# A four-direction scan kernel on one NeuronCore: rows freed by one copy and split later, and half products in the last states

## The chip, the cores and the metric

The kernel runs on one core of a Trainium2 chip. The metric is the device time of one execution in microseconds (us), the median of several runs.

## The reference, cut to what matters

Four images of 384 channels by 32 x 32 pixels (1024 positions) pass through two layers. The first is a group norm and a selective scan in four directions, with a layer norm, a GELU and a residual. The second is causal attention and a mixture of four experts. What the change touches is the scan:

```python
x_dbl = jnp.einsum('bkdl,kcd->bkcl', xs, x_proj_weight)
dts, Bs, Cs = (x_dbl[:, :, :R], x_dbl[:, :, R:R + N], x_dbl[:, :, R + N:])
...
def step(h, inp):
    dtt, ut, bt, ct = inp
    dA = jnp.exp(dtt[..., None] * A)
    h = h * dA + (dtt * ut)[..., None] * bt[:, :, None, :]
    y = jnp.einsum('bkdn,bkn->bkd', h, ct)
    return (h, y)
```

Here N is 16 states and R is 12. Per image and direction, a projection of the input gives 12 + 16 + 16 rows of 1024 numbers: R rows for the step sizes dt, N rows of B and N rows of C. Each state n needs B's row n and C's row n spread over all channels.

## The kernel before, in words

The work is cut into 4 images, 4 **steps** k per image (the directions) and 16 **states** n per step. The 384 channels are 3 tiles j of 128 partitions. Below, "state 6 of step 1" means k = 1 and n = 6, with n counted from 0. All loops are unrolled, and each engine has its program in the order written in the code. Semaphores tie them.

For one state the engines do this (the function names are those of the code):

- **ACT** computes the decay exp(dt * A) of a tile into PSUM banks 0 and 1 (`decay`, L626). There is one such place, so the decay of tile j+1 waits for the scan of tile j.
- **PE** spreads a B row over the 128 partitions, by a matmul of the row with a selector, in two halves of 512 columns for images 1 to 3 (`b_half`, L1293). It writes PSUM bank 2, the **row bank**, which holds one half at a time. The next row matmul waits until the last content is read.
- **DVE** multiplies the row bank with dt * u (`inputs`, L949, 128x1536), which frees the bank. It then scans each tile (`scan`, L964) and, where `halves` allows, multiplies the first 512 columns of one or two tiles by a C row in the row bank (`outputs`, L975, with `c_half` on PE, L1298).
- **POOL** multiplies the rest of each tile by the C row, which a DMA has spread in SBUF (`product`, L503), and adds it to the sum (`total`, L519). DVE's scan of a tile in the next state waits for that tile's `total`.

DVE's order in a state is: scan 0, first half of the next state's inputs, scan 1, outputs, scan 2, second half of the inputs. `halves` gives POOL's work on two half tiles to DVE from state 4 of step 1 on and on one half tile before that, but on none in state 15, in states 6 and 7 and in two states of step 2.

During states 6 to 10 the rows of the **next** step are made. In states 6 and 7 (`rows_at`) PE's `make_rows` (L1238) puts 512 columns of the 128 projected rows into the row bank. ACT's `copy_rows` copies them twice: in float32 to `xd` (L597) and in bfloat16 to `bcs` (L598). DVE's `split_half` (L929), which stands after scan 2, subtracts the bfloat16 copy from the row bank into `rest`, and only this subtraction frees the bank. Then PE can fill the next B half, and DVE's `inputs` behind it can go on. In state 8, `split_middle` on ACT (L606) and `split_rest` on DVE (L935), and in state 9 `split_last` on ACT (L610) make the second and third bfloat16 parts of the rows. PE's selector adds up the three parts, so that the spread row is as exact as float32.

Images 1 to 3 have the previous image's layer norm, attention and experts placed between the scan's instructions (`side`, `experts` and `third`): steps 0 and the start of 1 carry the norms and the attention, the rest of steps 1 to 3 the experts (on PE L1464 and L1482, on ACT L753, on DVE L1104 and L1110). Image 0 runs alone, with other banks and orders. After image 3 its norms, attention and experts run alone.

On PE the order is fixed: in a state `slot` issues B half 0, a third of the side work, what `between` gives (rows, sums or a C half), the second third, B half 1, and the last third. A row matmul that waits for its bank holds up all the matmuls behind it.

Of the kernel before, what the change touches and what calls it, by code (L numbers as in the profile page):

```python
# [41 lines left out]
def build(nc, x, xpw, dtw, chan, wqkv, gate_w, gate_b, b1, b2, wpk, gmat, lower, out):  # L42
    with ExitStack() as ctx:
# [98 lines left out]
        first_full = sem("first_image_rows_full")  # L142
        first_free = sem("first_image_rows_split")
# [58 lines left out]
        USES = 3 * (N - 1) + NH  # L202
# [52 lines left out]
        def b_use(kk, n, s):  # L255

            if isinstance(kk, int) and kk < K:
                return first_uses["b", kk, n, s]
            return kk * USES + (LATER_USES + (3 * (n - 1) + 2 * s + NH if n else s))

        def x_use(kk, n):
            if isinstance(kk, int) and kk < K:
                return first_uses["x", kk, n]
            return kk * USES + (LATER_USES + (3 * n + 1 + NH))

        def dt_use(kk, j, s):
            return kk * (CT * NH) + (j * NH + s)

        def rows_use(b, k, s):
            return 2 + s if first_of_all(b, k) else x_use(b * K + (k - 1), ROW_N + s)  # L270

        def sums_use(b, stat):
            return stat if is_int(b, 0) else x_use(b * K + (GN_K - K), SUM_N + stat)

        def from_first(b, k):

            return 0 < b * K + k <= K

        def first_use(b, k, s):
            return (b * K + k - 1) * NH + s  # L280
# [265 lines left out]
        def _(act):  # L546
# [99 lines left out]
            def first_window(b, k, n):  # L646
# [13 lines left out]
                if n == DT_N:  # L660
                    split_middle(*after)
# [995 lines left out]
```

## Time and profile before

| | us |
|---|---|
| median of 3 runs (4385.1 to 4387.33) | 4386.78 |
| the profiled execution | 4386.51 |
| its span, from the first to the last instruction | 4384.7 |

In the profile, L12 is line 12 of the kernel. "Idle before" is the time that an engine stood still ahead of an instruction, and the name behind the arrow is what it is thought to have waited for. Releasers are inferred, and "remote" or "another core" stands where none was found. The granted clock is the share of full speed that TensorE was allowed. DVE's `scan` is TENSOR_TENSOR_SCAN in the trace and SCALAR_TENSOR_TENSOR in the lists of order.

### The profile page before, as it was taken

Reading aid. Unit: us, or ns where it says so; the run is one execution under the profiler, and the core shown is the slowest. Engines: PE = TensorE matmul, PEld = TensorE weight load, DVE = VectorE, ACT = ScalarE, POOL = GpSimd, SP = SyncE. Lnnn points to the kernel's source line nnn. Section 1 sums busy time; section 2 is a strip of 40 time slices with the busy share of each in tenths; the row PEclk is TensorE's granted clock in tenths of the full one; section 3 lists DMA queues with packets and bytes.
Section 4 is the critical chain, followed back from the end, with each engine's and each line's share of the span. In section 5 each row is a group of like instructions: output and inputs, shape, how many; then the busy total and the mean of one; then the engine's idle time right before and its main releaser. Section 6 shows DMA issues by size and latency. Waiting matters only on the chain.

```text
span 4384.7 us, 26784 instructions
## 1 busy us (share of the span) xinstructions
PE 3491.1 (80%) x9118; PEld 1639.4 (37%) x9228; DVE 3284.9 (75%) x2095; ACT 1996.2 (46%) x2071; POOL 3077.2 (70%) x1422
## 2 busy tenths in 40 slices
PE   5655666477898989476898998486998986989999
PEld 2222222145443433155343333254343432644443
DVE  5999899889788988889788889898898885110000
ACT  2433334344565656344656555444656554111111
POOL 3888788789788988798888888798899885000000
PEclk8777777678899999688999999687999998989999
DMA  2111111111232223111232232111232221012222
GB/s 82 51 47 44 48 43 60 48 34 56 78 103 96 99 96 104 54 39 56 92 101 94 96 111 81 55 40 72 96 104 90 98 96 61 22 43 72 79 72 72
DMA packets 79408, 316.22 MB, mean 72 GB/s; under 512 B 9244, under 2 KB 16284, under 8 KB 79272
## 3 DMA queue, kind: packets, MB, share of 16 engines
q1 hardware_dynamic: 79272, 314.51, 21.2%
q8 instruction: 73, 1.20, 0.1%
q14 instruction: 63, 0.52, 0.0%
HBM read 306.55 MB, written 7.93 MB: 72 GB/s over the span
## 4 chain that ended last, share of the span: by engine, by line
PE 32%; DVE 28%; ACT 16%; POOL 12%; issue 11%; another core or an unknown queue 0%; DMA 0%; SPq 0%; POOLq 0%; DVEq 0%; ACTq 0%
DVE h L964 17%; PE ps L1464 11%; PE ps L1482 9%; POOL h L503 6%; POOL acc L519 6%; ACT ps L626 6%; DVE dbu L949 5%; ACT L626 3%; PE ps L1198 3%; ACT hid L753 2%; PE ps L1327 2%; ACT L753 2%; PE ps L1380 1%; PE ps L1359 1%; DVE dtu L940 1%
## 5 line engine op out<-in xcount | busy, mean ns | idle before, releaser
L503 POOL TENSOR_TENSOR h<-h,cbc 128x1024 f32<-128x1024 f32 (+1 forms) x768 | 1572.8, 2052 | 519.3 <-DVE h L964 517.4
L964 DVE TENSOR_TENSOR_SCAN h<-ps,dbu 128x1024 f32<-128x1024 f32 x768 | 1756.1, 2287 | 185.7 <-ACT ps L626 155.9
L519 POOL TENSOR_TENSOR acc<-acc,h 128x1024 f32<-128x1024 f32 x620 | 1472.3, 2388 | 78.1 <-ACT acc L565 27.8
L626 ACT ACTIVATE ps<-dt,ch 128x1024 f32<-128x1024 f32 x768 | 858.7, 1118 | 1451.6 <-DVE h L964 1448.9
L1482 PE MATMUL ps<-hid,ring 128*128 128x512 f32 x2304 | 1081.6, 612 | 18.0 <-DVE tmp L929 9.4
L1464 PE MATMUL ps<-xln,ring 128*128 128x512 f32 x2304 | 1055.1, 603 | 27.6 <-ACT dt L616 24.1
L949 DVE TENSOR_TENSOR dbu<-dtu,ps 128x1536 f32<-128x1536 f32 (+2 forms) x576 | 897.9, 1559 | 157.5 <-PE ps L1293 127.5
L1464 PEld LDWEIGHTS ps<-xln,ring 128*128 128x128 f32 x2304 | 445.6, 194 | 568.5 <-issue 526.4
L1482 PEld LDWEIGHTS ps<-hid,ring 128*128 128x128 f32 x2304 | 447.8, 196 | 541.9 <-issue 512.1
L753 ACT ACTIVATE hid<-ps,b_sb 128x512 f32<-128x512 f32 x384 | 256.4, 686 | 454.0 <-PE ps L1464 452.3
L1293 PE MATMUL ps<-bcs,sel 128*128 128x512 bf16 (+2 forms) x503 | 196.1, 390 | 305.5 <-DVE dbu L949 222.4
L1327 PE MATMUL ps<-h,ident 128*128 128x512 f32 x512 | 352.5, 829 | 102.5 <-POOL h L503 102.5
L1104 DVE SCALAR_TENSOR_TENSOR ps<-ps,b_sb,gbc 128x512 f32<-128x512 f32 x96 | 66.1, 749 | 484.4 <-PE ps L1482 484.4
L1293 PEld LDWEIGHTS ps<-bcs,sel 128*128 128x128 bf16 x576 | 59.9, 104 | 539.2 <-DVE dbu L949 308.9
L626 ACT ACT_TABLE_LOAD x184 | 236.1, 1283 | 25.4 <-DVE h L964 22.1
L753 ACT ACT_TABLE_LOAD x145 | 186.0, 1283 | 103.7 <-PE ps L1464 101.3
L1327 PEld LDWEIGHTS ps<-h,ident 128*128 128x128 f32 x512 | 128.6, 270 | 256.1 <-POOL h L503 131.8
L975 DVE TENSOR_TENSOR h<-h,ps 128x1024 f32<-128x1024 f32 (+1 forms) x154 | 160.2, 1040 | 30.1 <-PE ps L1298 19.8
L1380 PE MATMUL ps<-pt,spare 128*128 128x128 f32 x864 | 125.1, 312 | 57.7 <-ACT gbc L715 31.4
L1380 PEld LDWEIGHTS ps<-pt,spare 128*128 128x128 f32 x864 | 119.7, 225 | 65.4 <-issue 65.4
L1298 PE MATMUL ps<-bcs,sel 128*128 128x512 bf16 x117 | 49.3, 422 | 118.0 <-DVE dbu L949 117.7
L1246 PE MATMUL ps<-xd,small 12*128 12x512 f32 x192 | 115.0, 715 | 27.2 <-DVE dbu L949 25.3
(127 smaller groups left out, 2183.8 us busy)
## 6 DMA issues: line engine op xcount, KB each, us to landing
ring<-in_wpk SPq DMA_DIRECT2D x192, 768.0 KB, 4.2
cbc<-c_rows SPq DMA_DIRECT2D x256, 512.0 KB, 3.7
spare<-in_x SPq DMA_DIRECT2D x7, 1536.0 KB, 7.9
out<-x SPq DMA_DIRECT2D x4, 1536.0 KB, 6.2
ring<-qk_rows SPq DMA_DIRECT2D x4, 576.0 KB, 5.9
ring<-in_wqkv SPq DMA_DIRECT2D x4, 576.0 KB, 7.0
tmp<-in_gmat SPq DMA_DIRECT2D x4, 448.0 KB, 3.5
u<-in_x SPq DMA_DIRECT2D x1, 1536.0 KB, 8.0
```

Source lines behind the costliest of these rows:

```text
L503: pool.tensor_tensor(h[:, j, first:], h[:, j, first:], cbc[:, n % 2, first:], ALU.mult).then_inc(hc_done, 1)
L519: pool.tensor_tensor(acc[:, j, :], so_far[:, j, :], h[:, j, :], ALU.add).then_inc(acc_done, count)
L626: act.activation(banks(DA, 2), dt[:, k % 2, j, :], ACT.Exp, scale=nega[:, j, n + k * N:n + k * N + 1]).then_inc(da_done, 1)
L753: act.activation(hid[:, p % 2, s, :], banks(PH + s), ACT.Gelu, bias=b1_sb[:, col:col + 1]).then_inc(gelu_done, 1)
L949: dve.tensor_tensor(dbu[:, n % 2, :, a:z], dtu[:, :, a:z], tiles(banks(RB)[:, 0:z - a], z - a), ALU.mult).then_inc(row_free, 1)
L964: dve.tensor_tensor_scan(rev(h[:, j, :], k), rev(banks(DA, 2), k), rev(dbu[:, n % 2, j, :], k), 0.0, ALU.mult, ALU.add).then_inc(scan_done, 1)
L975: dve.tensor_tensor(t, t, banks(RB).unsqueeze(1).broadcast_to([P, j, HALF]), ALU.mult).then_inc(row_free, 1)
L1293: pe.matmul(banks(RB)[:, 0:z - a], one_row(n), bcs[:, k % 2, a:z], start=True, stop=True).then_inc(row_full, 1)
L1327: mm = pe.matmul(banks(PH + j * NH + s), ident[:], h[:, j, s * HALF:(s + 1) * HALF], start=False, stop=last)
L1380: mm = pe.matmul(banks(PO)[:, o * P:(o + 1) * P], vv[:, s, o * P:(o + 1) * P], pt[:, s * P:(s + 1) * P], start=(s == 0), stop=(s == i))
L1464: mm = pe.matmul(banks(PH + s), w1[:, c, s * P:(s + 1) * P], xln[:, c, chunk * HALF:(chunk + 1) * HALF], start=(c == 0), stop=(c == CT - 1))
L1482: mm = pe.matmul(banks(PY + o), w2[:, s, o * P:(o + 1) * P], hid[:, p % 2, s, :], start=(p == 0 and s == 0), stop=(p == PAIRS - 1 and s == 1))
```

## The change

The bookkeeping of the row bank's uses is rewritten: one function, `count_uses`, walks through the whole program and numbers the uses of the row bank and of bank 7, and `may_fill`, `filled` and `emptied` give the semaphore values. Image 0 keeps its order. Three things change in the work:

1. **Rows, 11 of the 15 later steps** (all rows made while images 1 to 3 are scanned: after steps 0 to 2 of each, and after step 3 of images 1 and 2). `copy_rows` makes one copy, to `xd`, and this frees the row bank. `split_half` is gone there. In state 8 a new `split_first` on ACT copies all of `xd` to `bcs`, and a new `split_first` on DVE subtracts `bcs` from `xd`, 128x1024, both in SBUF. `split_middle` and `split_rest` move to state 9, `split_last` to state 10. The step-size matmuls wait for the copy and not for the split.
2. **State 15 of each step of images 1 to 3** (12 states) gets half products: one half tile in step 0, two in steps 1 to 3. That is 21 half tiles that go from POOL to DVE.
3. **The order in state 15**: PE fills the C row first, and the next step's B half 0 moves from the head of the state behind the second third of the side work. It fills after DVE's `outputs`.

```diff
@@ halves
-            if is_int(b, 0) or n == N - 1 or rows_at(b, k, n) is not None or sums_at(b, k, n) is not None:
+            if b == 0 or rows_at(b, k, n) is not None or sums_at(b, k, n) is not None:
                 return 0
             return 2 if k * N + n >= SIDE else 1
...
@@ scalar: copy_rows
-                act.activation(xd[:, part], rows, ACT.Copy)
+                if kk > K:
+                    act.activation(xd[:, part], rows, ACT.Copy).then_inc(emptied(use)[0], 1)
+                    return
+                act.activation(xd[:, part], rows, ACT.Copy)
                 act.activation(bcs[:, k % 2, part], rows, ACT.Copy).then_inc(split_step, 1)
+            def split_first(b, k):
+                act.wait_ge(*emptied(("rows", b, k, NH - 1)))
+                act.activation(bcs[:, k % 2, :], xd[:], ACT.Copy).then_inc(split_step, 1)
...
@@ scalar: first_window
                 if n == DT_N:
+                    split_first(*after)
+                if n == DT_N + 1:
                     split_middle(*after)
-                if n == DT_N + 1:
+                if n == DT_N + 2:
                     split_last(*after)
...
@@ vector
+            def split_first(b, k):
+                dve.wait_ge(split_step, (b * K + k) * SPLIT_STEPS + 1)
+                dve.tensor_tensor(rest[:], xd[:], bcs[:, k % 2, :], ALU.subtract).then_inc(split_step, 1)
...
@@ vector: slot
-                if after and n == (DT_N + 1 if is_int(b, 0) else DT_N):
+                if after and n == DT_N and b:
+                    split_first(*after)
+                if after and n == DT_N + 1:
                     split_rest(*after)
...
                 scan(b, k, n, 2)
-                if new_rows is not None and not first:
-                    split_half(*after, new_rows)
...
@@ tensor: step_half
-                    pe.wait_ge(split_step, (b * K + k) * SPLIT_STEPS + 2)
+                    if b * K + k > K:
+                        pe.wait_ge(*emptied(("rows", b, k, NH - 1)))
+                    else:
+                        pe.wait_ge(split_step, (b * K + k) * SPLIT_STEPS + 2)
...
@@ tensor: between
+                if halves(b, k, n):
+                    c_half(b, k, n)
+                elif rows_at(b, k, n) is not None:
                     make_rows(*following(b, k), rows_at(b, k, n))
...
@@ tensor: slot
                 if n < N - 1:
                     b_half(b, k, n + 1, 0)
-                elif after:
-                    b_half(*after, 0, 0)
+                else:
+                    between(b, k, n)
...
                 if n < N - 1:
                     b_half(b, k, n + 1, 1)
+                elif after:
+                    b_half(*after, 0, 0)
```

How the change moves instructions is shown at three places. The lines of the changed kernel have other numbers: L949, L964, L975, L935, L1293, L1298, L1464, L1482 and L1471 of before are L959, L974, L986, L945, L1306, L1312, L1478, L1496 and L1485 there.

On **DVE**, image 2, step 1, from scans 1 and 2 of state 7 to scan 2 of state 8, before (`h<-ps,dbu` is a scan, `dbu<-dtu,ps` the inputs, `tmp<-` a split, `h<-h,ps` the outputs):

```order
L964 SCALAR_TENSOR_TENSOR h<-ps,dbu 128x1024 x2
L929 TENSOR_TENSOR tmp<-ps,bcs 128x512
L949 TENSOR_TENSOR dbu<-dtu,ps 128x3x512
L964 SCALAR_TENSOR_TENSOR h<-ps,dbu 128x1024
L949 TENSOR_TENSOR dbu<-dtu,ps 128x3x512
L964 SCALAR_TENSOR_TENSOR h<-ps,dbu 128x1024
L935 TENSOR_TENSOR tmp<-tmp,bcs 32x1024
L975 TENSOR_TENSOR h<-h,ps 128x2x512
L964 SCALAR_TENSOR_TENSOR h<-ps,dbu 128x1024
```

and with the change:

```order
L974 SCALAR_TENSOR_TENSOR h<-ps,dbu 128x1024 x2
L959 TENSOR_TENSOR dbu<-dtu,ps 128x3x512
L974 SCALAR_TENSOR_TENSOR h<-ps,dbu 128x1024
L959 TENSOR_TENSOR dbu<-dtu,ps 128x3x512
L974 SCALAR_TENSOR_TENSOR h<-ps,dbu 128x1024
L940 TENSOR_TENSOR tmp<-xd,bcs 128x1024
L986 TENSOR_TENSOR h<-h,ps 128x2x512
L974 SCALAR_TENSOR_TENSOR h<-ps,dbu 128x1024
```

The split between the scans and the inputs of state 7 is gone, as is its like in state 6. In state 8 the subtraction over 32 partitions is replaced by one over 128 partitions that reads `xd`.

On **DVE** in state 9 of the same step, from scan 0 to scan 2, before:

```order
L964 SCALAR_TENSOR_TENSOR h<-ps,dbu 128x1024
L949 TENSOR_TENSOR dbu<-dtu,ps 128x3x512
L964 SCALAR_TENSOR_TENSOR h<-ps,dbu 128x1024
L975 TENSOR_TENSOR h<-h,ps 128x2x512
L964 SCALAR_TENSOR_TENSOR h<-ps,dbu 128x1024
```

and with the change, from the same scan on:

```order
L974 SCALAR_TENSOR_TENSOR h<-ps,dbu 128x1024
L959 TENSOR_TENSOR dbu<-dtu,ps 128x3x512
L974 SCALAR_TENSOR_TENSOR h<-ps,dbu 128x1024
L945 TENSOR_TENSOR tmp<-tmp,bcs 32x1024
L986 TENSOR_TENSOR h<-h,ps 128x2x512
L974 SCALAR_TENSOR_TENSOR h<-ps,dbu 128x1024
```

A subtraction over 32 partitions now stands between scan 1 and the outputs of state 9, where none stood.

On **PE** at state 15 of step 1 of image 2 (`bcs,sel` are the row matmuls, the rest the experts), before, from the head of the state (its first row is the second B half of the state ahead):

```order
L1293 MATMUL ps<-bcs,sel 128x512
L1482 MATMUL ps<-hid,ring 128x512 x6
L1293 MATMUL ps<-bcs,sel 128x512
L1464 MATMUL ps<-xln,ring 128x512 x6
L1471 MATMUL ps<-small,ident 128x512
L1482 MATMUL ps<-hid,ring 128x512 x6
L1464 MATMUL ps<-xln,ring 128x512 x6
L1293 MATMUL ps<-bcs,sel 128x512 x2
```

and with the change:

```order
L1306 MATMUL ps<-bcs,sel 128x512
L1496 MATMUL ps<-hid,ring 128x512 x6
L1312 MATMUL ps<-bcs,sel 128x512
L1478 MATMUL ps<-xln,ring 128x512 x6
L1485 MATMUL ps<-small,ident 128x512
L1496 MATMUL ps<-hid,ring 128x512 x4
L1306 MATMUL ps<-bcs,sel 128x512
L1496 MATMUL ps<-hid,ring 128x512 x2
L1478 MATMUL ps<-xln,ring 128x512 x6
L1306 MATMUL ps<-bcs,sel 128x512 x2
```

The C row (L1312) stands at the head of the state, and the next step's first B half stands four L1496 matmuls behind the L1485, where it stood at the head.

## Rows read from the trace of the kernel before

**Rows 1.** The page, part 1: busy time of each engine and its share of the span
```profile
PE 3491.1 (80%) x9118; PEld 1639.4 (37%) x9228; DVE 3284.9 (75%) x2095; ACT 1996.2 (46%) x2071; POOL 3077.2 (70%) x1422
```

**Rows 2.** Groups of instructions by line and shape: busy us, mean ns, idle before
```profile
L929 DVE TENSOR_TENSOR tmp<-ps,bcs 128x512 f32<-128x512 f32 x32 | 21.4, 669 | 10.7 <-ACT bcs L598 10.5
L597 ACT ACTIVATE xd<-ps 128x512 f32<-128x512 f32 x32 | 18.7, 584 | 19.6 <-PE ps L1238 19.6
L935 DVE TENSOR_TENSOR tmp<-tmp,bcs 32x1024 f32<-32x1024 f32 x16 | 21.7, 1359 | 1.6 <-ACT bcs L606 1.1
...
L503 POOL TENSOR_TENSOR h<-h,cbc 128x1024 f32<-128x1024 f32 x511 | 1235.0, 2421 | 303.7 <-DVE h L964 302.9
L503 POOL TENSOR_TENSOR h<-h,cbc 128x512 f32<-128x512 f32 x257 | 338.2, 1318 | 215.5 <-DVE h L964 214.5
L975 DVE TENSOR_TENSOR h<-h,ps 128x1024 f32<-128x1024 f32 x103 | 125.8, 1222 | 26.4 <-PE ps L1298 16.6
L964 DVE TENSOR_TENSOR_SCAN h<-ps,dbu 128x1024 f32<-128x1024 f32 x768 | 1756.1, 2287 | 185.7 <-ACT ps L626 155.9 <-POOL acc L519 12.4 <-PE ps L1327 0.6
```

**Rows 3.** Chain of waits, image 2, step 1, states 6 to 9: start us, us, what
```profile
2129.72 0.59 DVE tmp L929
...
2130.36 0.39 PE ps L1293
2130.75 6.86 PE ps L1464 x12
...
2146.55 0.59 DVE tmp L929
...
2147.42 2.73 PE ps L1482 x4
2150.15 6.01 PE ps L1464 x12
...
2165.26 5.43 PE ps L1464 x12
```

**Rows 4.** Timeline there: start us, us, engine, instruction, [idle before <-releaser]
```profile
2126.19 1.88 PE L1482 MATMUL ps<-hid,ring 128*128 128x512 f32 x4
2127.34 0.58 ACT L597 ACTIVATE xd<-ps 128x512 f32<-128x512 f32 x1
...
2129.64 4.66 POOL L519 TENSOR_TENSOR acc<-acc,h 128x1024 f32<-128x1024 f32 x2
...
2144.17 0.58 ACT L597 ACTIVATE xd<-ps 128x512 f32<-128x512 f32 x1
...
2156.40 1.75 DVE L949 TENSOR_TENSOR dbu<-dtu,ps 128x1536 f32<-128x1536 f32 x1 [4.70 <-PE ps L1293]
...
2161.66 1.22 DVE L935 TENSOR_TENSOR tmp<-tmp,bcs 32x1024 f32<-32x1024 f32 x1
2161.70 2.31 POOL L503 TENSOR_TENSOR h<-h,cbc 128x512 f32<-128x512 f32 x1 [5.61 <-DVE h L964]
```

**Rows 5.** Windows: stretch, its length, busy us (count) of each engine, granted clock
```profile
2130.50:2137.70 7.20, 7.20 (x15) 3.09 (x15) 4.04 (x2) 2.41 (x4) 7.12 (x4) 0.76 0.16 61
...
1883.70:1938.50 54.80, 41.88 (x162) 27.03 (x164) 50.14 (x38) 30.24 (x42) 54.49 (x26) 0.83 0.12 40
```

**Rows 6.** Timeline, image 2, step 3, states 6, 7 and 10
```profile
2600.00 0.39 PE L1293 MATMUL ps<-bcs,sel 128*128 128x512 bf16 x1 [1.64 <-DVE tmp L929]
...
2615.14 0.39 PE L1293 MATMUL ps<-bcs,sel 128*128 128x512 bf16 x1 [2.91 <-DVE tmp L929]
...
2650.20 2.29 DVE L964 TENSOR_TENSOR_SCAN h<-ps,dbu 128x1024 f32<-128x1024 f32 x1 [0.93 <-POOL acc L519]
```

**Rows 7.** Timeline at state 15: image 2, steps 0 and 3, and the end of image 3
```profile
2017.00 7.99 PE L1380 MATMUL ps<-pt,spare 128*128 128x128 f32 x48 [5.92 <-ACT pt L732]
...
2727.15 3.31 DVE L940 TENSOR_TENSOR dtu<-dt,u 128x1024 f32<-128x1024 f32 x1
...
3676.56 7.55 PE L1198 MATMUL ps<-acc,mean_w 128*128 128x512 f32 x12 [11.22 <-POOL acc L519]
```

More of the change, by code:

```diff
@@ L309, in build, with count_uses @@
-        first_uses = count_first_uses()
-        LATER_USES = len(first_uses) - K * USES
+        def count_uses():
+            row, eighth = [("sums", 0, 0), ("sums", 0, 1), ("rows", 0, 0, 0), ("rows", 0, 0, 1)], []
+            row += [("b", 0, 0, 0, s) for s in range(len(THIRDS))]
+            for b in range(NB):
+                for k in range(K):
+                    for n in range(N):
+                        at = (b, k, n + 1) if n + 1 < N else following(b, k) and following(b, k) + (0,)
+                        new_rows, stat = rows_at(b, k, n), sums_at(b, k, n)
+                        fills = [("b",) + at + (s,) for s in range(len(columns(at[0])))] if at else []
+                        others = [("c", b, k, n)] if halves(b, k, n) else []
+                        if stat is not None:
+                            others.append(("sums", b + 1, stat))
+                        if new_rows is not None:
+                            (others if b else eighth).append(("rows",) + following(b, k) + (new_rows,))
+                        row += others + fills if n == N - 1 else fills[:1] + others + fills[1:]
+            return {use: (place, i) for place, order in enumerate((row, eighth)) for i, use in enumerate(order)}
@@ L312, in pieces, with bank_of, may_fill, filled @@
+        def bank_of(use):
+            return (RB, PO)[uses[use][0]]
+        def may_fill(use):
+            place, i = uses[use]
+            return (eighth_free, i) if place else (row_free, i + 1)
+        def filled(use):
+            place, i = uses[use]
+            return (eighth_full if place else row_full), i + 1
+        def emptied(use):
+            place, i = uses[use]
+            return (eighth_free, i + 1) if place else (row_free, i + 2)
         def pieces(m, part):
@@ L927, in split_half @@
                 dve.wait_ge(split_step, (b * K + k) * SPLIT_STEPS + (s + 1))
[L928 to L930 removed]
+                use = "rows", b, k, s
+                dve.tensor_tensor(rest[:, part], banks(bank_of(use)), bcs[:, k % 2, part], ALU.subtract
+                                  ).then_inc(emptied(use)[0], 1)
+            def split_first(b, k):
+                dve.wait_ge(split_step, (b * K + k) * SPLIT_STEPS + 1)
+                dve.tensor_tensor(rest[:], xd[:], bcs[:, k % 2, :], ALU.subtract).then_inc(split_step, 1)
             def split_rest(b, k):
```

121 lines of the change are left out of this document (43 added, 78 removed).

## The prediction

> **What bounds the kernel now.** I read the busy times first: PE 80%, DVE 75%, POOL 70%, ACT 46% [rows 1]. No engine is full, so the time lies in who waits for whom, and this differs from step to step. The next view is therefore the chain of waits around the states in which rows are made, since the change acts there. Steps of one number look alike in images 1 to 3, so I read image 2.
>
> In **step 1** the chain runs through the split itself: DVE's L929 ends, the row matmul L1293 starts 0.05 us later, and twelve L1464 follow [rows 3]. State 7 repeats it, with the L1482 behind it. So PE, with the experts in its queue, stands still until DVE has split the rows, and ACT's GELU, the decay and DVE's scans come after these matmuls. At the end of that chain DVE waits 4.70 us for a row matmul in state 8 [rows 4]. The halt also costs clock: in the stretch behind the first PE wait TensorE was granted 0.76 of 2.4 GHz, a mixture of its levels of 2.4 and 1.2 GHz [rows 5], and the twelve matmuls took 6.86 us there and 5.43 us in a later state without such a wait [rows 3]. **Step 3** of images 1 and 2 has the same chain, with PE waits of 1.64 and 2.91 us on L929 [rows 6]. L929 is on the chain in these five steps, ten of its 22 places. In **step 0** POOL is busy for 54.49 of 54.80 us in states 6 to 9 [rows 5], and in step 2 PE's own experts and POOL come last. There, what DVE and PE win is not the time.
>
> **The change, part by part.**
>
> *Rows, step 1 (three times).* In state 6 the float32 copy ends at 2127.34 + 0.58 = 2127.92, and PE's own work at 2126.19 + 1.88 = 2128.07 [rows 4]. The row matmul starts at 2130.36 [rows 3] and could start at 2128.07: 2.3 us. PE then has no gap, so I take the later 5.43 for the twelve matmuls instead of 6.86: 1.4 us. All that follows moves forward by 3.7. In state 7 the split ends at 2146.55 + 0.59 = 2147.14 [rows 3] and the copy at 2144.17 + 0.58 = 2144.75 [rows 4]: 2.4 us more. The next matmuls take 2.73 + 6.01 = 8.74 now, and at full clock 1.88 [rows 4] + 5.43 = 7.31 [rows 3]: 1.4 us. Together **7.5 us** by DVE's wait in state 8. The limit next to it is POOL, whose sum of tile 0 scan 0 of state 8 needs. Its two sums of state 6 end at 2129.64 + 4.66 = 2134.30 [rows 4]. Five instructions follow up to that sum (product and sum of tile 2, products of tiles 0 and 1, the sum), at 4.66 / 2 = 2.33 each: 2146.0. The scan takes 2.29 [rows 2], so DVE is free at 2148.3, and PE lets it go on at 2156.40 - 7.5 = 2148.9 [rows 4]. The 7.5 just fit.
>
> What is added: DVE's whole subtraction in state 8 takes the place of L935, which took 1.22 us [rows 4] for as many elements in a row; ACT's copy lies under scan 1, as L606 does. In state 9 one subtraction more of 1.2 us stands before the outputs, and DVE has no idle time behind it until the expert's sum. So 7.5 - 1.2 = 6.3, and **three times 6.3 = 18.9 us**. The L929 (0.669 us [rows 2]) and the bfloat16 copies that go are contained in these differences. ACT's copy moved to state 10 (some 1.2, as two of L597's 0.584 [rows 2]) lies under a scan of 2.29.
>
> *Rows, step 3 (twice).* State 6 gives PE's wait of 1.64, with no slow matmuls behind. State 7 has a wait of 2.91, of which I take the 2.4 of step 1, as the order is the same, and 1.3 for the clock behind it. That is 5.3. In state 9 the added 1.2 falls in front of a scan that waits 0.93 anyway [rows 6]: 0.3. **Twice 5.0 = 10.0 us.**
>
> *Rows, step 2 (three times).* **0**: the row matmul there comes after PE's own experts, and the added subtraction of state 9 lands in a wait like that of rows 6.
>
> *Rows, step 0 (three times).* DVE's shorter path hides nothing, as POOL is full. But the added subtraction reads two operands in SBUF, and POOL pays for such: the half product beside L935 took 2.31 us [rows 4] where its mean is 1.318 [rows 2]. One more such meeting in state 9 costs POOL about 1.1 (2.31 less 1.318, and a hand-over). **Three times 1.1 = 3.3 us lost.** Its bounds are 0, if the meeting falls into idle time of POOL, and 2.4, a whole POOL instruction.
>
> The Trainium skill, page SBUF — State Buffer, section "SBUF: two separate sides", says that a VectorE instruction with two SBUF inputs and a GpSimd instruction share one pair of ports under an exclusive lock, and that the loser waits for the whole instruction. That speaks against this change, which takes the subtraction out of PSUM. By the row of L935 (DVE first, 1.22 us) the sum is the one below; by the rule with DVE as the loser each time it is the third case below.
>
> *State 15.* A half product costs DVE 1.222 us for two tiles [rows 2] and saves POOL 2.421 - 1.318 = 1.1 per tile [rows 2]. In step 0 PE's 48 matmuls (7.99 us, [rows 7]) are late already, and the moved B half now stands ahead of them and waits for DVE's outputs: the outputs of one tile (0.7, a little over half of the 1.222 [rows 2]) stand between, and with the row matmul I take 0.8. Three times, **2.4 lost**; the bounds are 0 and 1.7, with DVE's dt * u before it no earlier than now and a full extra hand-over. In steps 1 and 2 the second B half comes last, behind PE's experts, and PE has one row matmul more (0.3, between 0 and the 0.39 of L1293 [rows 3]): six times, **1.8 lost**. The 1.2 on DVE hide under DVE's wait for that half. In step 3 of images 1 and 2 nothing covers DVE. Yet its last dt * u takes 3.31 us [rows 7], of which about 1.1 is work and the rest waiting for POOL's sum. With POOL two half products ahead this wait shrinks by about 2.0, against 1.2 for the product: twice **0.8 gained** = 1.6. At the end of image 3, PE waits 11.22 us for POOL's last sum [rows 7] and POOL has two half products less, while DVE's product fits in front of a scan that waits for its decay: **2.1 gained**. Bounds for all of state 15 are 12 x 1.2 = 14 us lost and 21 x 1.1 = 23 gained; the waits named here are nearest to neither, so I keep the sum, 0.5 lost.
>
> *Costed at nothing:* the numbering of semaphores (no instruction), the earlier store of the C rows (64 KB, read 7 states later), the step-size matmuls' earlier release (PE reaches them two states after the copy). If that cover went, the matmul of the step sizes would be what is late next.
>
> Sum: 18.9 + 10.0 - 3.3 - 2.4 - 1.8 + 1.6 + 2.1 = 25.1 us. The profiled execution took 4386.5 (the median is 4386.8, so it needs no correction), and 4386.5 - 25.1 = **4361**. Without the clock terms (1.4 + 1.4 and 1.3 per step) it is 11.0 less gain, 4372; with the gain of step 1 in step 2 at half strength, 9 more, 4352.
>
> A measurement of this kernel tells a change of over 0.2%, about 8.8 us, from none.
>
> **The rivals.**
>
> *POOL takes the place of the split (no change).* If scan 0 of states 7 and 8 waits for POOL's sums in step 1 and 3 as it does in step 0, only DVE's own instructions are saved: two splits of 0.67 and two row matmuls of 0.44 behind them [rows 3] less the new 1.2, that is 1.0 in five steps, 5.0. With the other terms, -3.3 - 2.4 - 1.8 + 1.6 + 2.1 = -3.8, the gain is 1.2: **4385**. For it: between 2148.3 and 2148.9 the slack is small. Against: in state 8 POOL itself waits 5.61 us for a scan [rows 4].
>
> *The subtraction waits for POOL (slower).* The split so far read the row bank in PSUM and one operand in SBUF, and it took 0.669 [rows 2]. The new one reads two in SBUF, and where such an instruction finds POOL working it takes 3.31 [rows 7] and not 1.2. The 3.31 is a wait for a sum of about 2.3 and then the work, as the page named above has it. The price is 2.1 for each of 22 subtractions that are new or moved, 46 us, and 4361 + 46 = **4407**. It decides when more than 12 of the 22 meet a running POOL instruction. For it: POOL is busy most of the time. Against: where both are released by the same scan, DVE started first, at 2161.66 against 2161.70, and took 1.22 [rows 4]; the 16 of L935 took 1.36 in the mean [rows 2].
>
> *The change doesn't do what it says:* DVE's order shows the splits gone in these 11 steps, so I give this nothing of its own.
>
> **How the numbers follow.** The forecast has 0.70, with its own range 4352 to 4373. POOL in place of the split has 0.16, the port 0.14. The range reaches to the second case, 4352 to 4386, and leaves out the third and little more. Faster by over 0.2%: 0.72, the forecast and the better part of the second; within 0.2%: 0.15; slower: 0.13.
>
> **What would show it.** In step 1 of image 2 no DVE wait over 1 us for a row matmul in state 8, the granted clock near 1.00 behind both row copies, and states 6 to 8 shorter by 7 us; step 3 by 5. In step 0, states 6 to 10 as long as before or 1 us longer. New subtractions at 1.2 us in state 8; if most take 3.3, the third case holds. In state 15 of step 0, PE's 48 matmuls start about 0.8 us later after ACT's copy. The forecast is wrong if step 1 keeps its length or if the five steps gain and later states give it back.

## The result, and the profile after

The changed kernel takes 4348.05 us (median of 4 runs, 4346.78 to 4351.39), the kernel before, beside it on the same chip, 4387.06 (4 runs). The ratio is 0.9912, with a 95% interval from 0.9898 to 0.9926: 39.0 us faster where 25.1 were forecast, and 4 us below the forecast's range.

The busy times of the page (first part) answer to [rows 1]:

```profile
PE 3468.4 (80%) x9129; PEld 1627.1 (37%) x9240; DVE 3280.1 (75%) x2096; ACT 1996.3 (46%) x2060; POOL 3063.7 (70%) x1422
```

No engine has much less to do. PE's busy time fell by 22.7 us though it has twelve row matmuls more: its matmuls ran at a higher granted clock in places. So again the time lies in waits. I compare the two traces state by state: a state's length goes from the start of its scan 0 to that of the next. Step 1 of image 2, in the timeline of the kernel after (start us, us, engine, instruction, [idle before <-releaser]), answers to [rows 3, 4]:

```profile
2116.55 0.58 ACT L593 ACTIVATE xd<-ps 128x512 f32<-128x512 f32 x1
2117.19 0.39 PE L1306 MATMUL ps<-bcs,sel 128*128 128x512 bf16 x1
2117.41 5.31 PE L1478 MATMUL ps<-xln,ring 128*128 128x512 f32 x12
...
2121.35 2.29 DVE L974 TENSOR_TENSOR_SCAN h<-ps,dbu 128x1024 f32<-128x1024 f32 x1 [0.77 <-POOL acc L514]
...
2130.15 1.88 PE L1496 MATMUL ps<-hid,ring 128*128 128x512 f32 x4 [0.19 <-issue]
2131.87 5.31 PE L1478 MATMUL ps<-xln,ring 128*128 128x512 f32 x12
...
2135.35 2.29 DVE L974 TENSOR_TENSOR_SCAN h<-ps,dbu 128x1024 f32<-128x1024 f32 x1 [2.03 <-POOL acc L514]
2137.56 1.73 DVE L959 TENSOR_TENSOR dbu<-dtu,ps 128x1536 f32<-128x1536 f32 x1
...
2142.58 2.01 DVE L940 TENSOR_TENSOR tmp<-xd,bcs 128x1024 f32<-128x1024 f32 x1
...
2157.22 1.22 DVE L945 TENSOR_TENSOR tmp<-tmp,bcs 32x1024 f32<-32x1024 f32 x1
```

The row matmul starts 0.06 us after the copy, PE no longer stands still, the twelve matmuls take 5.31 us and not 6.86, and DVE's inputs in state 8 wait for nothing where they waited 4.70. What comes last now is POOL: scan 0 waits 0.77 and 2.03 us for its sum. The granted clock behind both row copies is full (windows: stretch, its length, busy us and count of PE, PEld, DVE, ACT, POOL, then the granted clock, DMA share and GB/s), against 0.76 in [rows 5]:

```profile
2117.20:2124.40 7.20, 7.20 (x19) 3.16 (x18) 6.43 (x4) 4.71 (x5) 7.20 (x4) 1.00 0.34 109
2131.85:2139.00 7.15, 7.15 (x18) 2.95 (x16) 5.12 (x3) 4.71 (x5) 7.15 (x4) 1.00 0.31 110
```

The groups by line and shape show what the meetings on DVE and POOL cost: the new subtraction takes 1796 ns in the mean, not 1.2 us, POOL's half product 1394 and not 1318 [rows 2]:

```profile
L498 POOL TENSOR_TENSOR h<-h,cbc 128x512 f32<-128x512 f32 x278 | 386.8, 1394 | 202.3 <-DVE h L974 200.9
...
L940 DVE TENSOR_TENSOR tmp<-xd,bcs 128x1024 f32<-128x1024 f32 x11 | 19.8, 1796 | 0.0
```

State 15, in the timeline: step 0, step 2 (both image 2) and the end of image 3, against [rows 7]:

```profile
2005.65 1.00 ACT L737 ACTIVATE pt<-ps 128x1024 f32<-128x1024 f32 x1
2006.33 0.68 DVE L986 TENSOR_TENSOR h<-h,ps 128x512 f32<-128x512 f32 x1
2007.15 0.59 PE L1306 MATMUL ps<-bcs,sel 128*128 128x512 bf16 x1 [6.46 <-DVE h L986]
2007.53 6.74 PE L1394 MATMUL ps<-pt,spare 128*128 128x128 f32 x48
...
2467.92 1.21 DVE L986 TENSOR_TENSOR h<-h,ps 128x1024 f32<-128x1024 f32 x1
2469.49 3.60 PE L1496 MATMUL ps<-hid,ring 128*128 128x512 f32 x8 [1.19 <-DVE h L986]
...
2478.49 1.75 DVE L959 TENSOR_TENSOR dbu<-dtu,ps 128x1536 f32<-128x1536 f32 x1 [4.05 <-PE ps L1306]
...
3638.24 7.09 PE L1210 MATMUL ps<-acc,mean_w 128*128 128x512 f32 x12 [9.11 <-POOL acc L514]
```

The terms of the forecast beside what the states of the two profiles give (us gained; sums over the images, lengths before minus after):

| term | forecast | found |
|---|---|---|
| step 1, states 6 to 10, three times | 18.9 | 21.0 |
| step 3, states 6 to 10, images 1 and 2 | 10.0 | 10.8 |
| step 2, states 6 to 10, three times | 0 | 3.6 |
| step 0, states 6 to 11, three times | -3.3 | 1.5 |
| state 15 of step 0 | -2.4 | -0.2 |
| state 15 of steps 1 and 2 | -1.8 | -0.6 and -4.1 |
| state 15 of step 3, images 1 and 2 | 1.6 | 1.9 |
| end of image 3 (PE waits 9.11 for 11.22) | 2.1 | 2.1 |
| step 3 of image 3, states 0 to 11 | - | 5.2 |
| all else (start, image 0, other states) | 0 | -2.7 |

### The profile page after: what moved, and what is told of

It reads as the page before. It is cut to its first block, busy times and chain, and to the rows that moved or that the text cites. A ratio compares the mean times of both kernels' runs of the same rounds, so it can differ in the third digit from the quotient of the medians.

```text
span 4346.2 us, 26831 instructions
## 1 busy us (share of the span) xinstructions
PE 3468.4 (80%) x9129; PEld 1627.1 (37%) x9240; DVE 3280.1 (75%) x2096; ACT 1996.3 (46%) x2060; POOL 3063.7 (70%) x1422
## 4 chain that ended last, share of the span: by engine, by line
PE 31%; DVE 28%; ACT 16%; POOL 14%; issue 10%; DMA 0%; another core or an unknown queue 0%; SPq 0%; POOLq 0%; DVEq 0%; ACTq 0%
DVE h L974 16%; PE ps L1478 11%; PE ps L1496 9%; POOL h L498 7%; POOL acc L514 7%; ACT ps L629 5%; DVE dbu L959 5%; ACT L629 3%; PE ps L1210 3%; PE ps L1341 2%; ACT hid L758 2%; ACT L758 2%; DVE dtu L950 1%; DVE ps L1116 1%; PE ps L1373 1%
## 5 line engine op out<-in xcount | busy, mean ns | idle before, releaser
L974 DVE TENSOR_TENSOR_SCAN h<-ps,dbu 128x1024 f32<-128x1024 f32 x768 | 1756.2, 2287 | 190.3 <-ACT ps L629 153.0
L1496 PE MATMUL ps<-hid,ring 128*128 128x512 f32 x2304 | 1074.8, 608 | 13.8 <-ACT gvar L578 4.9
L1478 PE MATMUL ps<-xln,ring 128*128 128x512 f32 x2304 | 1045.8, 599 | 22.5 <-ACT dt L619 17.8
L959 DVE TENSOR_TENSOR dbu<-dtu,ps 128x1536 f32<-128x1536 f32 (+2 forms) x576 | 897.8, 1559 | 122.9 <-PE ps L1306 103.9
L1496 PEld LDWEIGHTS ps<-hid,ring 128*128 128x128 f32 x2304 | 446.4, 195 | 537.6 <-issue 510.3
L1478 PEld LDWEIGHTS ps<-xln,ring 128*128 128x128 f32 x2304 | 440.9, 192 | 550.1 <-issue 517.6
L1306 PE MATMUL ps<-bcs,sel 128*128 128x512 bf16 (+2 forms) x506 | 196.8, 389 | 296.3 <-DVE dbu L959 216.4
L1306 PEld LDWEIGHTS ps<-bcs,sel 128*128 128x128 bf16 x576 | 59.9, 104 | 544.9 <-DVE dbu L959 304.3
L986 DVE TENSOR_TENSOR h<-h,ps 128x1024 f32<-128x1024 f32 (+1 forms) x166 | 173.1, 1043 | 28.0 <-PE ps L1312 18.2
L1312 PE MATMUL ps<-bcs,sel 128*128 128x512 bf16 x125 | 52.6, 420 | 146.7 <-DVE dbu L959 146.7
```

The lines of the kernel that those rows point to most:

```text
L959: dve.tensor_tensor(dbu[:, n % 2, :, a:z], dtu[:, :, a:z], tiles(banks(RB)[:, 0:z - a], z - a), ALU.mult).then_inc(row_free, 1)
L974: dve.tensor_tensor_scan(rev(h[:, j, :], k), rev(banks(DA, 2), k), rev(dbu[:, n % 2, j, :], k), 0.0, ALU.mult, ALU.add).then_inc(scan_done, 1)
L986: dve.tensor_tensor(t, t, banks(bank_of(use)).unsqueeze(1).broadcast_to([P, j, HALF]), ALU.mult).then_inc(emptied(use)[0], 1)
L1306: pe.matmul(banks(RB)[:, 0:z - a], one_row(n), bcs[:, k % 2, a:z], start=True, stop=True).then_inc(row_full, 1)
L1478: mm = pe.matmul(banks(PH + s), w1[:, c, s * P:(s + 1) * P], xln[:, c, chunk * HALF:(chunk + 1) * HALF], start=(c == 0), stop=(c == CT - 1))
L1496: mm = pe.matmul(banks(PY + o), w2[:, s, o * P:(o + 1) * P], hid[:, p % 2, s, :], start=(p == 0 and s == 0), stop=(p == PAIRS - 1 and s == 1))
```

## The experiments

Four theories go through them. **Release**: PE is let go by the copy, and that carries the gain. **Fewer instructions**: what counts is the splits that DVE no longer makes in front of its inputs. **Clock**: part of the gain lies in stretches where the granted clock differs from program to program; a stretch in which it falls is called a dip here. **Moment**: whether the clock falls there depends on when PE's halt comes. Each run is compared with runs of the kernel before on the same chip (4386 to 4388 us). This table has the gains from the states of one profile each, before minus run, in us; "i3 s3" is step 3 of image 3, states 0 to 11, and "end 15" the state 15 of steps 0, 1, 2 and 3.

| run | median | ratio, 95% interval | step 1 | step 3 | step 2 | step 0 | end 15 | i3 s3 |
|---|---|---|---|---|---|---|---|---|
| e1 rows only | 4346.95 | 0.9904 [0.9891, 0.9918] | 21.0 | 11.8 | 2.0 | 2.3 | 1.9, 0.1, 0, 0 | 0.2 |
| e2 state 15 only | 4387.44 | 1.0002 [0.9993, 1.0011] | 0.0 | 1.7 | -1.8 | -0.5 | -0.8, -0.6, -4.1, 1.9 | 0.2 |
| e3 rows in 5 steps | 4350.71 | 0.9916 [0.9903, 0.993] | 21.0 | 11.8 | 3.4 | -0.6 | 0.2, 0, 0, 0 | 2.9 |
| e4 early release | 4356.52 | 0.9931 [0.9918, 0.9945] | 23.4 | 11.0 | -14.4 | -2.7 | 1.1, 5.1, 0, 0 | 5.6 |
| e5 late release | 4408.76 | 1.0044 [1.003, 1.0057] | -6.6 | -4.5 | 4.8 | -7.8 | 0.2, 3.4, 0, 0 | 1.7 |
| e6 order in state 15 | 4384.75 | 0.9991 [0.9983, 1.0] | 0.0 | 0.0 | -2.0 | -0.5 | 0.1, -0.7, 0, 0 | 5.7 |
| e7 rows, end of step 3 | 4335.24 | 0.9877 [0.9864, 0.9891] | 21.0 | 11.8 | 1.9 | 2.3 | 1.8, 1.7, 0, 1.9 | 5.8 |
| e8 two ways | 4340.38 | 0.9893 [0.9879, 0.9906] | 23.4 | 11.8 | 1.9 | 2.3 | 1.8, 1.7, 0, 1.9 | 0.7 |
| e9 late release, from the bank | 4359.9 | 0.994 [0.9928, 0.9953] | 4.5 | 4.5 | 3.5 | 2.1 | 2.0, 5.1, 0, 0 | 5.9 |
| e10 rows in steps 0 and 2 | 4369.36 | 0.9962 [0.9949, 0.9976] | 3.5 | 0.0 | 1.9 | 2.3 | 1.8, 1.7, 0, 0 | 5.9 |
| e11 rows only again | 4347.6 | 0.9911 [0.9897, 0.9924] | 21.0 | 11.8 | 2.7 | 2.2 | 1.9, 0.1, 0, 0 | 0.2 |
| e12 as e7 again | 4336.57 | 0.9886 [0.9872, 0.9899] | 21.0 | 11.8 | 1.9 | 2.3 | 1.8, 1.7, 0, 1.9 | 5.8 |

**e1, rows only.** State 15 is as before:

```diff
+        def old_end(b, k, n):
+            return n == N - 1
...
-            if b == 0 or rows_at(b, k, n) is not None ...
+            if b == 0 or old_end(b, k, n) or rows_at(b, k, n) is not None ...
...
-                else:
+                elif not old_end(b, k, n):
                     between(b, k, n)
+                elif after:
+                    b_half(*after, 0, 0)
...
```

> The kernel after with state 15 as before (no half products there, B half 0 of the next step first). Theory 'release' (PE is let go by the copy, and that carries the gain; state 15 is worth, by the lengths of the states in the two profiles, -0.3 us in step 0, -0.6 in step 1, -4.5 in step 2, +2.0 in step 3 and +2.1 at the end of image 3, so -1.3): 4347 us, within 3 of the kernel after. By the terms of the forecast (25.6 of gain without state 15): 4361. Rival 'clock' (some 9 us of the gain, in states without rows, come from a granted clock that differs from program to program): anywhere from 4346 to 4357, with step 3 of image 3 as the stretch that differs.

The rows alone give the whole gain, 39.8 us. Step 3 of image 3 has the length of before here, so the "clock" theory's place is right. State 15 makes up for it: as it was before, it gives 2.0 us over steps 0 to 3, where the kernel after loses 3.0.

**e2, state 15 only.** The rows go the old way:

```diff
+            return kk > K and (False)
...
-                if kk > K:
+                if new_way(b, k):
                     act.activation(xd[:, part], rows, ACT.Copy).then_inc(emptied(use)[0], 1)
...
```

> The kernel after with the rows as before (two copies, split from the bank), state 15 as in the change. Theory 'release': the end of the steps alone is worth about -1.3 us, so 4386 to 4390. Rival 'end' (the half products in state 15 carry the gain that the forecast missed, 14 us): 4373. Rival 'clock': step 3 of image 3 (states 0, 6 and 8) is shorter by up to 5 us here too, 4383, though no row is made there.

State 15 is worth nothing in sum. Its states agree with those of the kernel after: -4.1 in step 2, +1.9 in step 3. (The 1.7 and -1.8 beside them lie in states 6 to 10, where this run has the order of the kernel before.)

**e3, rows in five steps.** As e1, and the new way only where the split was on the chain:

```diff
+            return kk > K and (kk % K in (0, 2))
...
```

> State 15 as before, and the rows go the new way only in the five steps where the split is on the chain (those made in step 1 of images 1 to 3 and in step 3 of images 1 and 2); steps 0 and 2 as before. Theory 'release': 21.1 + 10.9 = 32 us of gain, 4355; with step 3 of image 3 as in the kernel after, 4350. Theory 'steps 0 and 2 gain too' (1.9 and 2.9 us there): 5 us slower than rows alone. By the forecast, which had steps 0 at a loss of 3.3: 3 us faster than rows alone.

36.1 us of the gain come with five of the eleven steps, 2.9 of them in step 3 of image 3. By the states step 0 is 2.9 us worse than in e1. The timeline of step 0, state 9, image 2, shows why. In e3, with the old rows:

```profile
1917.31 3.58 POOL L505 TENSOR_TENSOR h<-h,cbc 128x512 f32<-128x512 f32 x2
1920.85 4.67 POOL L521 TENSOR_TENSOR acc<-acc,h 128x1024 f32<-128x1024 f32 x2
1923.27 2.33 DVE L1072 TENSOR_SCALAR diag<-ident,rinv 128x128 f32<-128x128 f32 x1
1925.52 2.28 DVE L982 TENSOR_TENSOR_SCAN h<-ps,dbu 128x1024 f32<-128x1024 f32 x1
```

and in e1, with the new:

```profile
1919.02 1.35 DVE L948 TENSOR_TENSOR tmp<-tmp,bcs 32x1024 f32<-32x1024 f32 x1
1919.25 4.56 POOL L501 TENSOR_TENSOR h<-h,cbc 128x512 f32<-128x512 f32 x2
1923.77 4.67 POOL L517 TENSOR_TENSOR acc<-acc,h 128x1024 f32<-128x1024 f32 x2
1925.72 0.50 DVE L1065 TENSOR_SCALAR diag<-ident,rinv 128x128 f32<-128x128 f32 x1
```

POOL pays what was forecast for the added subtraction: 4.56 for 3.58, 1.0 us. But the diagonal that DVE writes behind it, and ahead of the next scan 0, had waited for POOL's second sum, 2.33 us, and now falls near the end of the first, 0.50. State 9 is 1.0 shorter, not longer.

**e4, early release.** As e1, but the splits stay where they were and read the copy, so DVE has as many instructions as before:

```diff
                     act.activation(xd[:, part], rows, ACT.Copy).then_inc(emptied(use)[0], 1)
+                    act.wait_ge(*emptied(use))
+                    act.activation(bcs[:, k % 2, part], xd[:, part], ACT.Copy).then_inc(split_step, 1)
                     return
...
+                if b * K + k > K:
+                    dve.wait_ge(split_step, split_base(b, k) + (2 * s + 1))
+                    dve.tensor_tensor(rest[:, part], xd[:, part], bcs[:, k % 2, part], ALU.subtract).then_inc(split_step, 1)
+                    return
...
```

> Rows only, state 15 as before: the copy frees the bank, but ACT copies each half again, from the float32 copy, and DVE splits each half after scan 2 of states 6 and 7, as before (out of SBUF now); the later parts stand in states 8 and 9 as before. DVE has as many instructions as before. Theory 'release': PE is let go as early as in the kernel after, so the gain of the five steps stays to at least two thirds: 4347 to 4360. Rival 'fewer instructions' (what counts is that DVE no longer splits twice in front of its inputs, 1.3 us a step and the row matmuls behind it): 4380 or more.

"Release" holds for steps 1 and 3: they gain 34.4 us though DVE still makes every split there. Step 2 loses 14.4. The timeline of image 2, steps 1 and 2, state 7 (and the head of state 8 behind it):

```profile
2132.99 2.38 DVE L944 TENSOR_TENSOR tmp<-xd,bcs 128x512 f32<-128x512 f32 x1
...
2363.97 2.76 DVE L944 TENSOR_TENSOR tmp<-xd,bcs 128x512 f32<-128x512 f32 x1
...
2368.46 0.61 PE L1320 MATMUL ps<-bcs,sel 128*128 128x512 bf16 x1 [4.61 <-DVE dbu L973]
```

Read from two SBUF tiles, a split of 0.67 us takes 2.76 where it meets POOL's sum. In step 2 the inputs and PE stand behind it. This is the forecast's third case, in another place. The clock adds to it, in the window behind that halt of PE:

```profile
2368.50:2375.50 7.00, 7.00 (x9) 2.44 (x9) 6.97 (x4) 3.07 (x3) 6.92 (x5) 0.50 0.26 84
```

**e5 and e9, late release.** The one late split of the change stays, but a DVE instruction on one column, after scan 2, frees the bank. In e5:

```diff
-                    act.activation(xd[:, part], rows, ACT.Copy).then_inc(emptied(use)[0], 1)
+                    act.activation(xd[:, part], rows, ACT.Copy).then_inc(row_copied, 1)
...
+            def free_rows(b, k, s):
+                dve.wait_ge(row_copied, (b * K + k - K - 1) * NH + (s + 1))
+                dve.tensor_tensor(rest[:, s:s + 1], xd[:, s * HALF:s * HALF + 1], xd[:, s * HALF:s * HALF + 1], ALU.subtract).then_inc(row_free, 1)
...
```

> Rows only, state 15 as before: ACT's one copy and the one late split in states 8 to 10 stay as in the change, but the copy does not free the row bank; an instruction of DVE on one column (128x1), placed after scan 2 of states 6 and 7 where the split stood, waits for the copy and frees it. So DVE keeps the saved work, and PE is let go as late as before (earlier by the split's own 0.67 at most). Theory 'release': most of the 32 us of the five steps is gone, 4375 to 4390. Rival 'fewer instructions': the gain stays, 4347 to 4357.

and e9 reads that column in PSUM:

```diff
+                dve.tensor_copy(rest[:, s:s + 1], banks(RB)[:, 0:1]).then_inc(row_free, 1)
...
```

> The late release again, with another freeing instruction: the one used first read two operands in SBUF and took 0.13 to 2.36 us for one column, so it paid for meetings with POOL itself. Now DVE copies one column of the row bank, which it reads in PSUM. Theory 'release': without those meetings (25 us in 22 places) the time falls by up to 25, but stays at 4375 to 4390, the gain gone or nearly. Rival 'fewer instructions': 4347 to 4357. Rival 'something else in the late release costs' : 4400 or more, as before.

The groups by line of e5 and of e9 show the instruction:

```profile
L944 DVE TENSOR_TENSOR tmp<-xd 128x1 f32<-128x1 f32 x22 | 26.0, 1180 | 0.0
```

```profile
L944 DVE COPY tmp<-ps 128x1 f32<-128x1 f32 x22 | 2.9, 132 | 0.0
```

So e5 measured its own probe, and only e9 speaks on the theories. Its time fell into neither range. By its states, of the 32.8 us that steps 1 and 3 win in e1, 9.0 are left. Not all of the difference is the release: in step 1 of image 1 e9 is 2.1 us longer than the kernel before, with the clock at 0.68 in state 10, while images 2 and 3, at a clock of 1.00, keep 3.3 of 7.0 each. The medians differ by less (13 us) because e9 has 5.6 us in step 3 of image 3 and 5.0 in state 15 of step 1 that e1 lacks, where neither edit acts. What is kept shows in e9's timeline of step 1, image 2:

```profile
2124.68 0.39 PE L1317 MATMUL ps<-bcs,sel 128*128 128x512 bf16 x1 [1.76 <-DVE tmp L944]
2124.91 5.31 PE L1489 MATMUL ps<-xln,ring 128*128 128x512 f32 x12
...
2139.28 0.39 PE L1317 MATMUL ps<-bcs,sel 128*128 128x512 bf16 x1 [2.37 <-DVE tmp L944]
...
2141.22 5.31 PE L1489 MATMUL ps<-xln,ring 128*128 128x512 f32 x12
```

PE's first wait is only 0.5 us shorter than the 2.3 that the forecast worked out from [rows 3, 4] (the split took 0.67 us and the probe 0.13), but the matmuls behind both waits run at full clock. So e9 has the forecast's clock terms, and what it lacks beside e1 in these two images is the removal of the waits.

**e6, order only.** In state 15 the order of the change, but no half products:

```diff
-            if b == 0 or rows_at(b, k, n) is not None ...
+            if b == 0 or n == N - 1 or rows_at(b, k, n) is not None ...
...
```

> Rows as before, and in state 15 only the order of the change: B half 0 of the next step is issued after the second third of PE's other work, but there is no C half and POOL does all its products. It tells which half of the change in state 15 costs the 1.4 us in step 2. If the moved half does: step 2 loses 1.4 three times and nothing is gained in step 3, 4390 to 4393. If the row matmul of C and DVE's product do: no loss in step 2, 4386 to 4388.

The moved half costs nothing in state 15 of step 2, and it gains nothing in step 3. (The median lies just below the second range: step 3 of image 3, with an unchanged order, is 5.7 shorter here.) The 1.4 in step 2 thus belong to the C half with DVE's product. Its rows are above: B half 0 waits for the outputs, and eight matmuls behind it start 1.19 later. In e1 these run through, in one row of the timeline, and the inputs behind wait 1.76 and not 4.05:

```profile
2465.25 5.31 PE L1499 MATMUL ps<-hid,ring 128*128 128x512 f32 x12
...
2475.97 1.75 DVE L962 TENSOR_TENSOR dbu<-dtu,ps 128x1536 f32<-128x1536 f32 x1 [1.76 <-remote]
```

**e7, e8: what is best of both.** e7 keeps the new state 15 in step 3 alone (`old_end` returns `n == N - 1 and k != K - 1`). e8 splits step 1's rows as in e4 besides:

```diff
+        def early(b, k):
+            kk = b * K + k
+            return kk > K and kk % K == 2
...
```

> The change's rows in all 11 steps, and its state 15 only in step 3 of images 1 to 3 (steps 0 to 2 as before). Theory 'ends add up' (state 15 gains 1.0 in step 3 of images 1 and 2 and 2 to 3 at the end of image 3, and loses 0.2 and 1.4 in steps 1 and 2): 4 to 5 us less than rows alone, 4342 to 4343, and 5 less than the kernel after. Rival 'clock' (single programs differ by up to 5 us in stretches where nothing changed): no difference that stands out, 4346 to 4350.

> As the run before, but in step 1 of images 1 to 3 the rows are split as in the run with the early release (second copy and half splits in states 6 and 7, out of SBUF; later parts in states 8 and 9), since step 1 was 2.7 us shorter there (9.8 against 7.1 of gain) and steps 0 and 2 longer. If the steps add up: 3 x 2.7 = 8 us less than the run before, 4334 to 4336. If what step 1 won was only moved into step 2 (whose state 8 lost 3.4 there): no gain over the run before, 4342.

e7 is the fastest version, 4335.24 us, 7 below the lower of its two ranges. By the states the new end gives 1.9 in step 3 of images 1 and 2, and the spans leave some 3 for the end of image 3, as expected; most of the rest of its lead of 11.7 over e1 is step 3 of image 3 (5.6). e8 has 2.4 more in step 1, as e4 had, keeps step 2, and loses 5.0 in step 3 of image 3, which both kernels run in the same order.

**e10, rows in steps 0 and 2** (`kk % K in (1, 3)`), state 15 as before:

> The complement of the run with five steps: state 15 as before, rows in the new way only in steps 0 and 2 of images 1 to 3. By the lengths of the states so far, step 0 is shorter by 1.5 us in states 9 to 11 of images 2 and 3 (and longer by 0.6 in image 1) and by 1 at its end, step 2 by 0.7: in all 5 to 7 of gain, 4380 to 4382. By the forecast: 3.3 lost in step 0 and nothing in step 2, 4391. Dips of the clock elsewhere blur the median by up to 5.

By the states the two steps give 4.2, and not the loss of 3.3 of the forecast. The rest of the 17 us is 5.9 in step 3 of image 3, 1.7 in one state 15 of step 1, 1.8 in state 15 of step 0 (e1, e7, e8 and e9, with the new rows and that state as before, have 1.8 to 2.0 there), and 3.5 in step 1, nearly all of it in image 3. There the old rows are made in the order of before, and PE still halts ahead of both row matmuls until DVE has split the rows, the first time for 2.29 us as the kernel before does. The timeline there:

```profile
3083.13 0.39 PE L1316 MATMUL ps<-bcs,sel 128*128 128x512 bf16 x1 [2.29 <-DVE tmp L942]
3083.35 5.31 PE L1488 MATMUL ps<-xln,ring 128*128 128x512 f32 x12
...
3098.26 0.39 PE L1316 MATMUL ps<-bcs,sel 128*128 128x512 bf16 x1 [2.91 <-DVE tmp L942]
...
3100.20 5.31 PE L1488 MATMUL ps<-xln,ring 128*128 128x512 f32 x12
```

The twelve matmuls take 5.31 us behind both halts, where they took 6.86 and 6.01 [rows 3], and states 7 and 8 are 1.70 shorter each. So 3.4 of the 7.0 us that step 1 wins per image are the clock, and it can stay full without the release. What e9 keeps, 3.3, is of that size.

**e11, e12: the same programs again.**

> The same program as the run with rows only. Theory 'clock dips come and go between executions': in this profile some stretch with an unchanged order (step 3 of image 3, state 15 of step 1, state 6 of step 2) has another length than in the first profile, by 1.7 to 5 us, with the granted clock at 0.5 in the longer one; the times scatter from 4339 to 4348 again. Rival 'a program has its dips for good': the two profiles agree state by state within 0.3.

> The same program as the run with rows in all 11 steps and the new state 15 only in step 3, beside the others on this chip. If its lead over rows alone (11.7 us in medians) is the new end of step 3 (4 to 5) and, for the rest, dips of the clock: 4 to 12 less than the run with rows only in the same call. If it is all dips: no lead.

e12 has the state lengths of e7 within 0.1 us in images 1 to 3, and e11 those of e1 within some 0.3 but for one stretch: in step 2 of image 1, state 6 is 1.7 shorter (clock 1.00 for 0.93) and state 9 1.1 longer. So a program keeps most of its dips, step 3 of image 3 among them; the theory of dips that come and go holds for that one stretch.

**s1 to s4: the same kernels, put off.** One input product of image 0 is done once (s1, s3) or four times (s2, s4) more, with the same result:

```diff
+                for r in range(1 if (b, k, n, s) == (0, 3, 8, 0) else 0):
+                    dve.tensor_tensor(dbu[:, n % 2, :, a:z], dtu[:, :, a:z], tiles(banks(RB)[:, 0:z - a], z - a), ALU.mult
+                                      ).then_inc(repeated, 1)
+                    dve.wait_ge(repeated, r + 1)
```

> The kernel before, with one input product of step 3, state 8, image 0 done twice (the second time with the same result), which puts off all that follows by about 1.2 us. Theory 'moment' (whether a short halt of PE ends in half the clock depends on when it falls, not on the change): some of the stretches of images 1 to 3 where the clock fell in the first profile keep it here, or others lose it, in steps of 1.7 to 5 us; 4379 to 4392. Rival 'change' (before has its dips because of its order): images 1 to 3 as before state by state, step 3 of image 3 with 18.8 us in state 6, 4388.

> The same with four repeats, about 5 us. Theory 'moment': other stretches with and without the dip than in the first profile, 4380 to 4396. Rival 'change': as the kernel before and 5 us later, 4392, state 6 of step 3 of image 3 at 18.8.

> The kernel after with one repeat. Theory 'moment': state 6 of step 3 of image 3 may take 18.8 us here as it did in the run with rows only, and state 6 of step 2 may differ by 1.7; 4341 to 4355. Rival 'change': 16.3 in that state and 4349.

> The kernel after with four repeats. Theory 'moment': as in the run before this one, 4343 to 4360. Rival 'change': 16.3 in that state and 4353.

The kernel before: 4390.33 and 4390.61 us (1.0006 [0.9997, 1.0016] both), and its images 1 to 3 keep their lengths within 0.9 us per step, dip included. The kernel after: 4336.5 (0.9884 [0.9869, 0.9899]) and 4339.97 (0.9893 [0.9878, 0.9907]), so with **more** work it is 11.5 and 8.1 us faster, below the ranges of both theories. Step 3 of image 3 is as in the kernel after. What is shorter lies mostly in image 1, as in state 10 of step 0 (2.1), with the same six matmuls. The timelines of the kernel after and of s3:

```profile
985.39 4.86 PE L1373 MATMUL ps<-xln,gbc 128*128 128x512 f32 x6
```

```profile
985.00 2.84 PE L1378 MATMUL ps<-xln,gbc 128*128 128x512 f32 x6
```

"Moment" holds for some stretches of the kernel after and for none of the kernel before.

## Why the prediction was wrong

The time came out below the range. In steps 1 and 3 the mechanism was the one forecast, with terms of another size. The step that failed is step 0's: it took POOL's busy time for the pace of the step and charged 3.3 us where 1.5 were won. Step 2 and state 15 were mis-sized, and step 3 of image 3, the largest single part of the miss, had no term at all.

- **Rows in steps 1 and 3**: 31.8 us by the states for 28.9. State 8 has no wait for a row matmul, the clock is 1.00 behind both copies, and POOL's sum comes last with 2.03, the limit that the forecast had found 0.6 us away. In step 1 states 6 to 8 give 7.6 per image for 7.5, and state 9 loses 0.6 and not 1.2. The clock has 1.7 at each of the two places (e10) for the forecast's 1.4. The waits are thus about half of the 7.0, and only the release took them away: e4 has all of the gain with every split still made, and e9, with the late release, keeps 3.3. The clock could stay full with the halts (e9, e10), but in the kernel before it fell behind them in all three images, and behind the copies of the runs with the release in none.
- **New subtraction at 1.2 us**: missed. In state 8 it takes 1.94 to 2.13 us in eight of the nine places in steps 0 to 2, 1.39 in the ninth and 1.20 in step 3. The case in which it waits for POOL came in part, about 0.8 in eight places and not 2.1 in 22. One column costs DVE 0.13 us from PSUM in e9 and 1.18 in the mean from two SBUF operands in e5. This bears out the rule that the prediction weighed (the Trainium skill, page SBUF — State Buffer, section "SBUF: two separate sides"), by which such an instruction and one of POOL shut each other out.
- **Step 0 at -3.3**: the step that failed. Its price was right (POOL lost 1.0), its effect was not. I took POOL's 54.49 busy of 54.80 us [rows 5] for work that sets the pace. But waits in a meeting count as busy too (the same two half products take 3.58 and 4.56), and the added subtraction moved a later meeting, on DVE's way to scan 0, which gained 1.8. Found: +1.5, +2.3 in e1 and e10, and 4.3 in s3 and s4, where state 10 of image 1 has no dip.
- **Step 2 at 0**: 3.6. e7, e10 and e12 show 1.9 of it with the new rows; which wait gives it no run separates. The other 1.7, in state 6 of image 2 (clock 1.00 for 0.93), is no work of the rows: e3 has it twice with the old ones.
- **State 15**: the forecast's sum was -0.5 and is -0.9. In step 0 PE's 48 matmuls of image 2 start 0.88 us after the end of ACT's copy, so late as forecast, and then win that back: they end 6.7 us after their start and not 7.99 [rows 7]. In image 3 they take 7.91, and the state is 0.6 longer. Beside e1, which has the new rows and wins 1.9 in this state as it was before, the new state 15 costs 2.1, near the 2.4 forecast; the 1.9 had no term. In step 2 the 1.2 on DVE did not hide, because PE's B half waits for DVE's outputs; I had priced the row matmul alone.
- **Step 3 of image 3**, 5.2, had no term. No row is made there and its order is unchanged. The window behind PE's halt in state 5, in the kernel before, in e1, in the kernel after and in e6:

```profile
3527.60:3534.60 7.00, 7.00 (x10) 2.87 (x10) 6.52 (x5) 2.75 (x3) 5.96 (x4) 0.53 0.00 0
```

```profile
3489.35:3496.35 7.00, 7.00 (x10) 2.74 (x10) 6.40 (x5) 2.75 (x3) 5.96 (x4) 0.54 0.00 1
```

```profile
3495.80:3502.80 7.00, 6.83 (x17) 2.97 (x17) 6.86 (x5) 2.75 (x3) 5.96 (x4) 1.00 0.00 0
```

```profile
3530.40:3537.40 7.00, 6.83 (x17) 2.97 (x17) 6.86 (x5) 2.75 (x3) 6.00 (x4) 1.00 0.00 0
```

Ten matmuls at half the clock in one pair, 17 at full clock in the other. e1 has the change's rows and the dip, e6 has the old rows and none: the dip goes neither with the rows nor with the half products. What decides it stays open. Putting off images 1 to 3 as a whole does not move it, so it is not the moment alone; something that the program did earlier within images 1 to 3 must matter, and no run here isolates that.

By the profiles the gain is 38.5 us, 13.4 above the forecast: 2.9 from the rows of steps 1 and 3, 4.8 from step 0, 3.6 from step 2, 5.2 from step 3 of image 3, -0.4 from state 15, and -2.7 from all else. At least 6.9 of these 13.4 are the clock by luck, no merit of the change and no fixed sum: the 5.2 lie in states whose order did not change, and e3 has the 1.7 of step 2 with the old rows. Put off by 1.2 us, the changed kernel gains 51 us.

## What to carry to other kernels

Free a shared bank with the earliest reader, and split the work behind it later: in step 1 the waits that this removes are about half of what is won, and the clock that fell behind these waits in the kernel before is the rest. A busy POOL is not a full POOL where DVE reads two SBUF tiles beside it, so look at who waits for whom at each meeting before charging it. Between programs that differ by under some 10 us, compare the lengths of the states and not the totals alone: dips of the clock in untouched stretches came to as much here.

## What the runs showed of the hardware

A DVE instruction on a single column took from 0.13 to 2.36 us (1.18 in the mean of 22) when it read two SBUF operands beside POOL, and 0.13 when it read PSUM. After PE's waits of 1.76 and 2.37 us in e9, and of 2.29 and 2.91 in e10, the granted clock stayed full, while behind one of 2.3 in the kernel before it was 0.76 [rows 5]; the length of the halt alone does not tell. And 1.2 us more work in image 0 made the kernel after 11.5 us faster, and the kernel before no faster.
